# Layer 1's mixing of a batch moves into that batch's own gate and up, and the quotient is turned in the y stage

## The diff under test

The order of the slots becomes: layer 0 of batch 0 (4 slots, ahead of the first matmul), and then for each batch b the four slots of its own layer 1 followed by the four of layer 0 of batch b+1. So each of batches 0 to 2 has 8 slots, and batch 3 has 4 of them, in its gate and up. No two slots in a row share a batch and block, so each has its own load, cap and exponential (32 in place of 20). The quotient of layer 1 is turned in the y stage, behind the first two row blocks, into the three banks of gate and up, and copied to xf one row block at a time. The stretch ahead of the first matmul is written out by hand, with GpSimd's low parts of the scales cut into pieces. In batch 3 the tables are split at j = 8, looked up at j = 8, 9 and 10, and the ranges move to the y stage.

```diff
-PLACES0 = (0, 2, 3, 4, 6, 8, 9, 10, 11, 12, 14)
 PLACES = (-1, 2, 4, 5, 7, 8, 10, 11, 12, 13)
+PLACES_LAST = (-1, 2, 3, 5, 6, 7)
...
-    steps = [(0, m, 0) for m in range(CT)] + [(0, m, 1) for m in range(CT)]
-    steps += [(b, m, l) for b in range(1, B) for m in range(CT) for l in range(2)]
+    steps = [(0, m, 0) for m in range(CT)]
+    for b in range(B):
+        steps += [(b, m, 1) for m in range(CT)]
+        steps += [(b + 1, m, 0) for m in range(CT) if b + 1 < B]
...
-        q1 = sb("q1", [P, CT + 1, T], f32)
+        q1 = sb("q1", [P, CT, T], f32)
...
-        places = [PLACES0] + [PLACES] * (B - 2) + [()]
+        places = [PLACES] * (B - 1) + [PLACES_LAST]
 
         def mixing(b, i):
 
             if i not in places[b]:
                 return None, None, None
-            start = 7 if b == 0 else 8 * (b + 1)
-            end = 8 * (b + 2)
-            k = start + places[b].index(i)
-            return (k if k < end else None, k - 1 if (b == 0 or k > start) and k <= end else None,
-                    k - 2 if b == 0 or k > start + 1 else None)
+            start = CT + 2 * CT * b
+            n = len(places[b]) - 2
+            at = places[b].index(i)
+            return (start + at if at < n else None, start + at - 1 if 1 <= at <= n else None,
+                    start + at - 2 if at >= 2 else None)
 
         def splits(b, i):
 
 
             if i < PAIRS or b == B - 1:
                 return []
-            ready = {m: max(PAIRS, places[b][steps.index((b + 1, m, 0)) - (7 if b == 0 else 8 * (b + 1)) + 2])
-                     for m in range(CT)}
+            ready = {m: max(PAIRS, PLACES[CT + m + 2]) for m in range(CT)}
...
-            return (3, 4, 5, 6, 5, 6, 1, 2)[i]
+            return (5, 6, 5, 6, 5, 6, 1, 2)[i]
+
+        def turn_bank(c):
+
+            return ps[:, c % FB, :]
...
@@ gpsimd, ahead of batch 0
-            for k in range(1, 7):
-                slot(k)
-                if k >= 2:
-                    low_product(k - 2)
-                if k == 2:
-                    g.wait_ge(s["scales_high"], 2)
-                    g.tensor_tensor(dn_b, ds_h, dn_a, ALU.subtract).then_inc(s["scales_low"], 1)
-                if k == 3:
-                    slope_signs()
-                if k == 5:
-                    split_base(0)
+            exponentials(1)
+            low_part(0, SPLIT)
+            seeded(0)
+            exponentials(2)
+            low_part(SPLIT, PAIRS - SPLIT)
+            seeded(1)
+            slope_signs()
+            split_base(0, (0,))
+            exponentials(3)
+            low_product(0)
+            seeded(2)
+            low_part(PAIRS, 1)
+            low_part(PAIRS + 2, 1)
+            split_base(0, (1,))
+            seeded(3)
+            split_base(0, (2,))
+            low_product(1)
+            low_part(PAIRS + 4, 2)
+            low_product(2)
+            split_base(0, (3,))
+            low_product(3)
+            low_product(4)
...
@@ scalar
+                if first and c == 0:
+                    q1_row(t)
...
+                if first and c + 1 < TC:
+                    q1_row(t + 1)
+
+            def q1_row(t):
+
+                c, b = t % TC, t // TC
+                a.wait_ge(s["quotient_turned"], t + 1)
+                if b > 0:
+                    a.wait_ge(s["slice_ready"], b)
+                a.activation(xf[:, c, :].rearrange("p (r q m) -> p m q r", q=2, m=CT),
+                             turn_bank(c).rearrange("p (m q r) -> p m q r", m=CT, q=2),
+                             ACT.Copy).then_inc(s["quotient_rows"], 1)
...
-                    if j == (4 if b == 0 else GATHER_AT + 1):
-                        q1_rows(b, range(YB))
-                    if j == 6:
-                        q1_rows(b, range(YB, TC))
-                    if b == B - 1 and j == 6:
+                    if b == B - 1 and j == 7:
                         for i in range(B - 1):
                             copy_chosen(i)
-                    if b == B - 1 and j == 8:
-                        copy_tables(range(4))
-                    if b == B - 1 and j == 10:
-                        copy_tables(range(4, 6))
+                    if b == B - 1 and j >= 8:
+                        copy_tables(range(2 * (j - 8), 2 * (j - 7)))
...
@@ tensor
+            def turn_quotient(b, cs):
+
+                pe.wait_ge(s["quotient_ready"], 2 * CT * (b + 1))
+                for c in cs:
+                    if c >= FB:
+                        pe.wait_ge(s["quotient_rows"], TC * b + c - FB + 1)
+                    for m in range(CT):
+                        last = nc.tensor.transpose(turn_bank(c)[:, P * m:P * (m + 1)], q1[:, m, P * c:P * (c + 1)], ident[:, :])
+                    last.then_inc(s["quotient_turned"], 1)
...
-                    if j == 4 or j == 6:
-                        pe.wait_ge(s["quotient_ready"], 8 * (b + 1))
-                        for c in (range(YB) if j == 4 else range(YB, TC)):
-                            if b == 0:
-                                pe.wait_ge(s["marks_copied"], 1)
-                            else:
-                                pe.wait_ge(s["tile_chosen"], b)
-                            if c >= YB:
-                                pe.wait_ge(s["quotient_rows"], TC * b + c - YB + 1)
-                            for m in range(CT):
-                                last = nc.tensor.transpose(y_bank(c)[:, P * m:P * (m + 1)],
-                                                           q1[:, (CT * b + m) % (CT + 1), P * c:P * (c + 1)], ident[:, :])
-                            last.then_inc(s["quotient_turned"], 1)
-                    if b == B - 1 and j == 5:
+                    if b == B - 1 and j == 7:
+                        pe.wait_ge(s["quotient_ready"], len(steps))
                         for i in range(B - 1):
                             turn_chosen(i)
-                    if b == B - 1 and j == 8:
+                    if b == B - 1 and j >= 8:
                         pe.wait_ge(s["tables_in_parts"], 3)
                         pe.wait_ge(s["chosen_copied"], B - 1)
-                        pe.wait_ge(s["quotient_rows"], NCH)
-                        look_up(range(4))
-                    if b == B - 1 and j == 10:
-                        pe.wait_ge(s["tables_copied"], 8)
-                        look_up(range(4, 6))
+                        if j > 8:
+                            pe.wait_ge(s["tables_copied"], 4 * (j - 8))
+                        look_up(range(2 * (j - 8), 2 * (j - 7)))
                 if b == 0:
                     pe.wait_ge(s["weights_low"], PAIRS + 6)
                     pe.wait_ge(s["weights_high"], PAIRS + 6)
                 for c in range(TC):
                     t = TC * b + c
-                    pe.wait_ge(s["quotient_rows"], TC * (b + 1))
+                    if t == 0:
+                        pe.wait_ge(s["marks_copied"], 1)
                     if c >= YB:
                         pe.wait_ge(s["mixed_ready"], t - YB + 1)
-                    if b == B - 1 and c < YB:
-                        pe.wait_ge(s["tables_copied"], 2 * c + 2)
+                    if b > 0 and c < YB:
+                        pe.wait_ge(s["tile_chosen"], b)
...
+                    if c < YB:
+                        turn_quotient(b, range(FB) if c == 0 else range(FB, TC))
...
@@ vector
-                    if l == 1 and CT * b + m > CT:
-                        v.wait_ge(s["quotient_turned"], TC * ((CT * b + m - CT - 1) // CT + 1))
-                    nc.vector.scalar_tensor_tensor(q1[:, (CT * b + m) % (CT + 1), :] if l else work_ps, F[:, i, 0, :], factors[1][2],
+                    if l == 1 and b > 0:
+                        v.wait_ge(s["quotient_turned"], TC * b)
+                    nc.vector.scalar_tensor_tensor(q1[:, m, :] if l else work_ps, F[:, i, 0, :], factors[1][2],
...
-            slot(0)
+            exponentials(0)
+            scans(0)
             gate_up_codes()
             exponentials(1)
             own_weight(0)
-            weigh_and_divide(0, None)
+            add_own(0)
+            floor_under(0)
             scans(1)
+            v.wait_ge(s["late_inputs_loaded"], 16 * 3)
+            nc.vector.tensor_reduce(ts[0:TILES, 0, 0:SLICE], Tg[0:TILES, 0, 0:SLICE * GRID].rearrange("p (j g) -> p j g", g=GRID),
+                                    axis=AX, op=ALU.add).then_inc(s["slopes_summed"], 1)
+            exponentials(2)
+            divide(0)
+            own_weight(1)
+            add_own(1)
+            floor_under(1)
+            products(0)
+            scans(2)
+            exponentials(3)
             down_codes()
-            for k in range(2, 7):
-                if fresh[k]:
-                    exponentials(shares[k])
-                own_weight(k - 1)
-                products(k - 2)
-                weigh_and_divide(k - 1, k - 2)
-                scans(k)
-                if k == 3:
-                    v.wait_ge(s["late_inputs_loaded"], 16 * 3)
```

(147 more changed lines are left out.)

## The program it belongs to

```
ek   = exp(min(k, 30)); ekv = ek * v            # k = v = side input, (4, 512, 512)
a_t  = a_(t-1) * decay + ekv_t                  # forward and backward scan over t
b_t  = b_(t-1) * decay + ek_t                   # the same
num  = nf + nb - ekv + exp(u + k) * v;  den = df + db - ek + exp(u + k)
q    = sigmoid(r) * num / max(den, 1e-8) * (0.8 + 0.2 * tf)      # layers 0 and 1, own decay and u
base = q of layer 0 with r = x
y    = (silu(base @ Wg) * (base @ Wu)) @ Wd     # 512 -> 2 x 1408 -> 512, weights from 4-bit codes
x1   = x + y / rms(y)                           # as the kernel has it
x2   = x1 + q of layer 1 with r = x1
out  = x2 + spline(routed 8 channels of layernorm(x2))
```

## The kernel as it stood

| | |
|---|---|
| median of three executions | 629.83 us |
| the profiled execution | 629.58 us, its span 627.8 us |
| PE busy | 409.3 us (65%) |
| DVE busy | 490.9 us (78%) |
| ACT busy | 315.3 us (50%) |
| POOL busy | 344.9 us (55%) |
| mean granted TensorE clock | 0.89 |

### Profiler output for the unedited kernel

One profiled execution on the slowest core, in us unless ns is written; L12 is line 12 of the kernel. 1 busy time (PEld: TensorE's weight loads), 2 busy tenths in 40 slices (PEclk: granted clock), 3 DMA queues, 4 the chain that ended last, 5 costly groups with the idle time before them and its releaser, 6 DMA issues.

```text
span 627.8 us, 6043 instructions
## 1 busy us (share of the span) xinstructions
PE 409.3 (65%) x1878; PEld 184.1 (29%) x1878; DVE 490.9 (78%) x690; ACT 315.3 (50%) x606; POOL 344.9 (55%) x284
## 2 busy tenths in 40 slices
PE   0000054857969696958687979585979999996300
PEld 0000011322423242523233434132434455443200
DVE  3799999998999875997988769979885385124686
ACT  2663554446635675436536745363476433346204
POOL 2658788667666662643656727445574341244237
PEclk9999998777989897988989889789999999998555
DMA  7400001100005010000000100000003000000004
GB/s 260 169 17 17 18 33 26 59 17 0 18 0 219 17 67 1 18 1 17 18 0 17 68 2 17 0 18 1 1 1 137 1 1 2 1 28 7 1 1 103
DMA packets 12786, 21.91 MB, mean 35 GB/s; under 512 B 2961, under 2 KB 3153, under 8 KB 12753
## 3 DMA queue, kind: packets, MB, share of 16 engines
q1 hardware_dynamic: 11312, 21.48, 9.6%
q0 software_dynamic: 1440, 0.04, 0.7%
HBM read 17.28 MB, written 4.24 MB: 34 GB/s over the span
## 4 chain that ended last, share of the span: by engine, by line
DVE 44%; PE 25%; issue 16%; ACT 7%; POOL 5%; DMA 2%; SPq 1%; POOLq 0%; DVEq 0%; ACTq 0%
DVE F L1002 10%; DVE G L1009 9%; PE ps L801 6%; PE ps L802 5%; PE ps L803 5%; DVE ps L1026 3%; POOL out L532 2%; DVE F L1018 2%; PE ps L914 2%; PE ps L916 2%; PE ps L915 2%; DVE Tg L1236 2%; DVE xs L1179 2%; DMA xTb<-in_xT 2%; DVE ps L1054 2%
## 5 line engine op out<-in xcount | busy, mean ns | idle before, releaser
L801 PE MATMUL ps<-base_hi,wg_hi 128*128 128x512 f16 x352 | 145.1, 412 | 84.4 <-DVE Tg L1232 64.1
L802 PE MATMUL ps<-base_lo,wg_hi 128*128 128x512 f16 x352 | 144.3, 410 | 0.0
L803 PE MATMUL ps<-base_hi,wg_lo 128*128 128x512 f16 x352 | 143.4, 407 | 0.0
L511 POOL TENSOR_TENSOR h_lo<-Tg,h_hi 128x512 f16<-128x512 f32 x44 | 52.9, 1203 | 141.6 <-ACT h_hi L747 141.6
L1009 DVE TENSOR_TENSOR_SCAN G<-ps,F 128x512 f32<-128x512 f32 x64 | 78.9, 1274 | 1.1
L914 PE MATMUL ps<-wd_hi,h_hi 128*128 128x512 f16 x176 | 68.8, 391 | 14.1 <-DVE xf L1148 12.6
L801 PEld LDWEIGHTS ps<-base_hi,wg_hi 128*128 128x128 f16 x352 | 36.4, 103 | 135.9 <-DVE Tg L1232 70.8
L916 PE MATMUL ps<-wd_hi,h_lo 128*128 128x512 f16 x176 | 68.8, 391 | 0.0
L915 PE MATMUL ps<-wd_lo,h_hi 128*128 128x512 bf16 x176 | 68.6, 390 | 0.0
L747 ACT ACTIVATE h_hi<-Tg 128x512 f16<-128x512 f32 x44 | 27.6, 627 | 60.5 <-DVE Tg L1236 60.5
L417 POOL TENSOR_TENSOR EU<-G,F 128x512 f32<-128x512 f32 x32 | 40.5, 1267 | 22.2 <-ACT F L580 22.2
(11 more groups left out here) (169 smaller groups left out, 860.5 us busy)
## 6 DMA issues: line engine op xcount, KB each, us to landing
kbuf<-in_kT SPq DMA_DIRECT2D x20, 256.0 KB, 3.0
xTb<-in_xT SPq DMA_DIRECT2D x4, 1024.0 KB, 5.9
z<-in_x SPq DMA_DIRECT2D x4, 1024.0 KB, 9.3
out<-z SPq DMA_DIRECT2D x16, 256.0 KB, 2.8
h_lo<-in_gu_pack SPq DMA_DIRECT2D x1, 704.0 KB, 6.6
xf<-in_gu_scale SPq DMA_DIRECT2D x1, 704.0 KB, 7.8
z<-in_dn_pack SPq DMA_DIRECT2D x1, 640.0 KB, 12.1
h_hi<-in_dn_scale SPq DMA_DIRECT2D x1, 640.0 KB, 12.7
```

Of the source, the lines that this page charges most:

```text
L511: g.tensor_tensor(h_lo[:, j, :], Tg[:, j % 2, :], h_hi[:, j, :], ALU.subtract).then_inc(s["hidden_low"], 1)
L801: nc.tensor.matmul(dst, wg_hi[:, m, cols], base_hi[:, m, :], start=(m == 0), stop=False)
L802: nc.tensor.matmul(dst, wg_hi[:, m, cols], base_lo[:, m, :], start=False, stop=False)
L803: return nc.tensor.matmul(dst, wg_lo[:, m, cols], base_hi[:, m, :], start=False, stop=(m == CT - 1))
```

## Measured

Change in run time: +3.4%.

The changed kernel takes 651.25 us (median of four executions, 648.41 to 653.52) against 629.3 us (median of four executions of the kernel before): the ratio is 1.0335, with a 95% interval of 1.0304 to 1.0366. It is slower by about 21 us, where 616 us was forecast.

What follows compares the result with a forecast made beforehand. It took VectorE's mixing to bound the start and the batches behind it, TensorE the last batch. Terms -19 - 12 + 5 + 2 + 12 = -12, then -2 more, gave 616 us, range 606 to 627.

Steps and rivals of the forecast that it cites:

- the four slots in batch 3's gate and up: Batch 3's gate and up: takes four slots, 35 us of VectorE work, adding 12 us to the time.
- a little for the tables that load later: Batch 3: an unsized allowance for tables loading later, inside the 12 us that also holds half of a 30 us gap.
- the work ahead of the first matmul: Before the first matmul: three scan sets with caps, two weightings and one division go, 23 us, taken as 19 us saved.
- Batch 0: Batch 0: one scan set, two weightings and three divisions less, about 15 us, taken as 12 us saved.
- The twelve extra shares: Batches 1 and 2 and their edges: twelve more caps of 0.49 us on VectorE plus short waits, about 5 us added.
- The tail: End of the kernel, after the last batch's stages: stays as it was, with no term in the sum.
- a base that is ready later: Mixing order: a base that is ready one place later costs about 2 us more.
- the quotient's turn: Gate and up: the quotient's turn leaves this stage, where TensorE waited 5.4 us for it, saving 2 us.
- The forecast's own other side: Batch 3: stretched by all 35 us of new VectorE work, nothing hidden, about 635 us; no chance of its own given.
- A slower kernel: Whole kernel: the chance of being slower was put at 0.07, against 0.87 for faster by over 0.3%.

## Review

### Why the prediction was wrong

The forecast was 14 us faster; the kernel is 21 us slower. The traces lie 18.8 us apart, so the miss to explain is 33 us. It has two large terms, of about 12 us each, and some small ones.

**Main cause of the slowdown: the four slots in batch 3's gate and up.** A slot is the mixing of 128 channels of a batch in one layer. This stage was bounded by TensorE, with VectorE about half idle, and the forecast said that it would hide most of the slots' 35 us of mixing and grow by 12 us. It grew by 27.5 us, from 56.2 to 83.7. With those four slots left out of the changed kernel the stage was 56.9 us and the kernel 622.3 us, 1.2% below the kernel before: the slots cost 28.9 us. They do so in two ways, of which the forecast had one about right.

**The step that failed: the path of the tables behind the last division.** The forecast had for them "a little for the tables that load later". But the banks and buffers of the turned tiles and tables are those of the mixing, so turning, loading, splitting and looking up came after the last slot, between j = 7 and 10, in front of matmuls that had nothing to do with them. With this work moved to the y stage, and the slots left where they were, the stage fell from 83.7 to 66.5 us and the kernel from 651.3 to 638.8 us, by 12.5 us (10.4 by the ratios). In the trace TensorE waits 6.2 us for the last division and 2.6 for the split tables, and 3.6 us go to matmuls at the lower clock behind the waits; the 4.8 us of turning and lookups moved with the work. Without the slots the same work stood at the same places, and the stage was 56.9 us: the 6.2 us and the lower clock come from the dependence on the last division, and the 2.6 us do not.

**The slots themselves: mis-sized, the idea about right.** The other 16.4 of the 28.9 us are the slots' own (a little more, since moving the tables also took away the wait of 2.6 us that is not of the slots' making). That is near half of their 35 us of VectorE work, and half hidden is what the forecast had assumed. Its sum was off: half of the 30 us in which TensorE was not busy in a mixed batch is 15, and it wrote 12 with the tables in it. What the other half hangs on: a gate and up tile needs two passes of VectorE before its banks are free, TensorE has three banks to work ahead in, and VectorE runs a slot's scans and passes in order between those passes. TensorE waited 12.3 us for the silu product in that stage, 7.1 us at once behind a set of scans, where the same stage before had 0.5 us of waits in all. With the tables away VectorE was busy for 38.90 of the stage's middle 42 us, so it had become the tighter engine there; spreading the slots over j = -1 to 10 left the stage as long (66.6 against 66.5 us).

**The second large term: the work ahead of the first matmul.** The forecast took away three scan sets, two weightings and a division, 23 us, and left 19 after waits; 7 came, 12 us of the miss. The step that failed was to count what stands earlier in the program and not what lies ahead of the last base, the gated input that the last block of channels gives the first product. This is read from the traces; no run tried it. Rows of VectorE and GpSimd in the kernel before, near the end of that stretch (start us, us):

```profile
78.69 0.69 DVE L1063 SCALAR_TENSOR_TENSOR xTb<-xTb,ps 128x512 f32<-128x512 f32 x1
...
81.92 2.47 DVE L1009 TENSOR_TENSOR_SCAN G<-ps,F 128x512 f32<-128x512 f32 x2
...
84.62 5.31 POOL L429 TENSOR_TENSOR base_lo<-xTb,base_hi 128x512 f16<-128x512 f32 x4
```

And in the changed kernel:

```profile
76.65 0.69 DVE L1060 SCALAR_TENSOR_TENSOR ps<-ps,G 128x512 f32<-128x512 f32 x1
...
78.10 0.69 DVE L1081 SCALAR_TENSOR_TENSOR xTb<-xTb,ps 128x512 f32<-128x512 f32 x1
...
79.64 2.31 POOL L459 TENSOR_TENSOR wg_lo<-wg_lo,xf 128x1024 bf16<-128x1024 f16 x1
81.91 1.15 POOL L430 TENSOR_TENSOR base_lo<-xTb,base_hi 128x512 f16<-128x512 f32 x1
```

The pass that writes the last block's base starts at 78.7 us before and at 78.1 us changed. Only one of the three scan sets, with one weighting, had lain ahead of it. What that one gave was used up: VectorE now waited 4.6 us for ScalarE's squares (1.3 before) with no other slot to fill the gap, the fifth weight product (1.4 and 2.5 us) stood ahead of the last division too, and the eight code passes for the down weights took 5.6 us in place of 2.6. The gain that did come lies behind the base, on GpSimd, which before made all four low parts at the end, up to 89.9 us, and now had the last one ready at 83.1.

**Small terms.** Batch 0 gave 9.4 us of 12. The twelve extra shares (a load, cap and exponential of the side input for every slot) were mis-sized: alone, on the kernel before, they cost 9.5 us (ratio 1.0151) and not 5. Twelve caps at 0.49 us are already 5.9 us without the short waits that were to be in the 5. And 0.49 us is the cap's mean in the first 90 us, while it is 1.0 us over the kernel, which by itself about doubles the term. In batches 1 and 2 of the changed kernel, which have eight of the shares, the growth is 6.3 us; the shares alone gave these two batches 7.5, so nothing of the growth has to be put down to the turning of the quotient in the y stage. Their gate and up became some 2 us shorter each and their y stages 5 us longer, which fits it, but this move was not tried alone. The tail grew by 1.4 us.

By stretches the miss is then: batch 3's gate and up 15.5 us, the start 12.0, batch 0 2.6, batches 1 and 2 1.3 (forecast 5 for the shares, 2 for a base that is ready later and -2 for the quotient's turn), and the tail 1.4, together 32.8 us. Of the 16.9 us of batch 3 and the tail, 12.3 fell away in the trace with the tables moved, and 4.6 were left. The forecast's own other side, with nothing of the 35 us hidden, was put at 635 us; by its own terms it is 639 (35 in place of 12), still 12 us short of the measured time, and not what happened, since half of the slots' work was hidden. A slower kernel had been given 7 in 100.

### What to carry to other kernels

When work moves to a later place, list what shares its buffers and waits for its end; here the turning and the table lookups, which had cost little more than their own time, then stood behind it and held up matmuls that did not need them. Idle time of an engine inside a stage that another bounds is not all free: add the new work to the engine's busy time there, and look at how far the bounding engine can run ahead (here three banks) beside the length of the piece put in its way (a scan set of 5 us). Here about half of it was hidden. And for the start, take the time at which the last input of the first product is ready and count back from it, and do not count what merely stands earlier in the program.

### What the runs showed of the hardware

The cap of the side input, a pass of VectorE from SBUF to SBUF with one input, takes 0.42 us at its shortest and 3.35 us at its longest in the kernel before. The longest, and GpSimd's instruction beside it, from the timelines of the two engines (start us, us):

```profile
262.95 3.35 DVE L988 TENSOR_SCALAR E<-kbuf 128x512 f32<-128x512 f32 x1
```

```profile
262.33 3.69 POOL L492 TENSOR_TENSOR xf<-xf,onehot 128x2048 f32<-128x2048 f32 x1 [2.58 <-DVE onehot L1168]
```

The cap ends at 266.30 us, 0.28 us behind the end of GpSimd's at 266.02: it stayed open until that instruction had ended and then ended at once. The Trainium skill, SBUF — State Buffer, section "Who interferes with whom", says that VectorE in a two-port mode, which by it the tensor_scalar operation can enter, and GpSimd lock each other out of a shared pair of ports for a whole instruction. By that rule, the trace agrees: its ends look like a cap that waited for GpSimd's instruction and not like one that was merely slowed.

TensorE's granted clock was 1.00 over the whole of batch 3's gate and up before. In the changed kernel it was 0.57 from 533 to 540 us, between its levels of 1.2 and 2.4 GHz, right behind an idle stretch of 6.2 us: matmuls followed each other every 0.43 us up to 538.7 us, and every 0.22 us from there. Behind the wait of 2.6 us, at 546.6 us, they ran at 0.43 us again for 2.5 us. With the four slots left out TensorE waited just as long at the same lookup, 2.59 us, and the clock stayed at 1.00; there it had been at full speed for the whole stage. A wait of TensorE can thus cost more than its own length, and whether it does is not told by the length alone.
